# A transformer with two mixtures of experts: each expert row carries its landing place, and each block scatters its outputs home

## The edit

Each row of `xall` gets four more elements; the first is the number of the row in `ys` where its output belongs, and the scatter into `xs` carries it along. Rows of padding carry numbers of a trash part of `ys` (`c_trash`). After each block GpSimd scatters the block's outputs with these numbers straight to their tokens' places in `ys`; plain loads of 2 or 3 tiles bring them to `back`. The second pick of layer 0 has a copy of its rows with its own numbers. `b2` is loaded to all partitions, and the evacuation of a block adds the expert's row of it; the bias products are gone. `xb` is a ring of 4 buffers, `yb` one of 2. The loops over blocks on the engines are unrolled.

```diff
 BLK = 128
 PICKS = (2, 1)
+DW = D + 4
+XRING, YRING = 4, 2
+LANDINGS = max(PICKS) * TILES * RP
+GROUPS = [range(0, 2), range(2, 5), range(5, 8), range(8, TILES)]
 
 BLOCKS = [(k * T - EXPERTS) // BLK + EXPERTS for k in PICKS]
...
 
         h = sb("h", [R, TILES, D])
-        xall = sb("xall", [R, TILES, D])
+        xall = sb("xall", [RP, TILES, max(PICKS), DW])
+        b2 = sb("b2", [BLK, EXPERTS, D])
         stats_all = sb("stats_all", [R, TILES, 6])
         means = sb("means", [R, TILES, 2])
...
         slot = sb("slot", [R, 2, TILES], I32)
         weight = sb("weight", [R, 2, TILES])
-        back = Room(w2_room.whole).take([R, 2, TILES, D])
-
-        xb = sb("xb", [BLK, D])
+        back = Room(w2_room.whole).take([RP, 2, TILES, D])
+
+        xb = [sb(f"xb_{p}", [BLK, DW]) for p in range(XRING)]
         xbT = sb("xbT", [KD + 1, 2, BLK])
 
...
         room = Room(scratch[0][:])
         hbT = room.take([128, FB, BLK])
-        yb = room.take([BLK, D])
+        yb = [room.take([BLK, D]) for _ in range(YRING)]
 
         def slots(name, shape, dt=F32):
...
         ones_set, tops_set = sem("ones_set"), sem("tops_set")
         fold_mm, folded, sinks_set, tail_cleared = (sem(x) for x in ("fold_mm", "folded", "sinks_set", "tail_cleared"))
-        M = [sems("logit_done gates_shifted gates_exp gates_done gatesT_mm gatesT_done bias_mm bias_added keep_done slots_mm "
-                  "experts_found slots_done scattered x_turned xbT_done up_mm gelu_done h_turned hbT_done down_mm "
+        M = [sems("logit_done gates_shifted gates_exp gates_done keep_done slots_mm "
+                  "rows_ready experts_found slots_done scattered x_turned xbT_done up_mm gelu_done h_turned hbT_done down_mm "
                   "y_evac h_done", f"_m{l}") for l in range(2)]
         w_in = [sem(f"w_in_{l}") for l in range(2)]
-        xb_in = [sem(f"xb_in_{l}") for l in range(2)]
-        y_stored = [sem(f"y_stored_{l}") for l in range(2)]
-        back_in = [sem(f"back_in_{t}") for t in range(TILES)]
+        xb_in = [[sem(f"xb_in_{l}_{p}") for p in range(XRING)] for l in range(2)]
+        y_stored = [[sem(f"y_stored_{l}_{p}") for p in range(YRING)] for l in range(2)]
+        back_in = [[sem(f"back_in_{g}_{j}") for j in range(2)] for g in range(len(GROUPS))]
+        rowof_in = sem("rowof_in")
         var_known, roots_done = sem("var_known"), sem("roots_done")
         zero_set, zero_filled = sem("zero_set"), sem("zero_filled")
...
         pool_step = sem("pool_step")
         out_done = sem("out_done")
-        xs = [nc.dram_tensor(f"xs{l}", (BLOCKS[l] * BLK, D), F32, kind="Internal").ap() for l in range(2)]
-        ys = [nc.dram_tensor(f"ys{l}", (BLOCKS[l] * BLK, D), F32, kind="Internal").ap() for l in range(2)]
-        backs = [16 * PICKS[0], 16 * (PICKS[0] + PICKS[1])]
+        xs = [nc.dram_tensor(f"xs{l}", (BLOCKS[l] * BLK, DW), F32, kind="Internal").ap() for l in range(2)]
+        ys = [nc.dram_tensor(f"ys{l}", (LANDINGS + BLOCKS[l] * BLK, D), F32, kind="Internal").ap() for l in range(2)]
 
         block = ctx.enter_context(nc.Block())
...
                 (w["shift"][:], a[f"shift{l}"]), (w["proj"][0:KD], a[f"proj{l}"].rearrange("(c p) n -> p c n", p=KD)),
                 (w["proj"][KD:KD + 1, 0], a[f"bproj{l}"]),
-                (w["gate"][:], a[f"gate{l}"].rearrange("(c p) n -> p c n", p=KD)),
-                (w["b2"][:], a[f"b2_{l}"])]
+                (w["gate"][:], a[f"gate{l}"].rearrange("(c p) n -> p c n", p=KD))]
         rest_loads += [(gain2[:], a["gain2"]), (shift2[:], a["shift2"]), (ropecos[:], a["c_cos"]),
                        (ropesin[:], a["c_sin"]), (sinks[:], a["sinks"]),
...
                        (blockno[:], a["c_blockno"])]
         FIRST_IN, TOK_IN, ATTN_IN, REST_IN = (16 * len(x) for x in (first_loads, tok_loads, attn_loads, rest_loads))
+
+        def load_landed(eng, l, j):
+
+            for p in range(YRING):
+                eng.wait_ge(y_stored[l][p], 16 * ((BLOCKS[l] - p + YRING - 1) // YRING))
+            landed = ys[l][j * TILES * RP:(j + 1) * TILES * RP].rearrange("(t p) d -> p t d", p=RP)
+            for g, tiles in enumerate(GROUPS):
+                at = slice(tiles[0], tiles[-1] + 1)
+                eng.dma_start(back[:, j, at], landed[:, at]).then_inc(back_in[g][j], 16)
 
         @block.sync
...
 
 
+            sp.dma_start(xall[:, :, :, D:DW], a["c_rowof"]).then_inc(rowof_in, 16)
             sp.wait_ge(zero_set, 1)
             for l in range(2):
-                sp.dma_start(xs[l].rearrange("(b p) d -> p b d", p=BLK),
-                             xb[:].unsqueeze(1).to_broadcast((BLK, BLOCKS[l], D))).then_inc(zero_filled, 16)
+                blank = xs[l].rearrange("(b p) d -> p b d", p=BLK)
+                sp.dma_start(blank[:, :, 0:D], xb[0][:, 0:D].unsqueeze(1).to_broadcast((BLK, BLOCKS[l], D))
+                             ).then_inc(zero_filled, 16)
+                sp.dma_start(blank[:, :, D:DW], a["c_trash"][:, 0:BLOCKS[l]]).then_inc(zero_filled, 16)
+                padded = ys[l][0:PICKS[l] * TILES * RP].rearrange("(t p) d -> t p d", p=RP)
+                sp.dma_start(padded[:, R], xb[0][0:PICKS[l] * TILES, 0:D]).then_inc(zero_filled, 16)
+                for j in range(PICKS[l]):
+                    sp.dma_start(padded[(j + 1) * TILES - 1, TAIL:R], xb[0][0:R - TAIL, 0:D]).then_inc(zero_filled, 16)
 
             def load_w1(l):
...
                     sp.dma_start(w2[:, b], a[f"w2_{l}"][:, b * 128:(b + 1) * 128, :].rearrange("e p n -> p e n")
                                  ).then_inc(w_in[l], 16)
+                sp.dma_start(b2[:], a[f"b2_{l}"].partition_broadcast(BLK)).then_inc(w_in[l], 16)
 
             def load_block(l, b):
-                at = slice(b * BLK, (b + 1) * BLK) if isinstance(b, int) else bass.ds(b * BLK, BLK)
-                if not isinstance(b, int) or b:
-                    sp.wait_ge(M[l]["x_turned"], b)
-                sp.dma_start(xb[:], xs[l][at, :]).then_inc(xb_in[l], 16)
-
-            def store_block(l, b):
-                at = slice(b * BLK, (b + 1) * BLK) if isinstance(b, int) else bass.ds(b * BLK, BLK)
-                sp.wait_ge(M[l]["y_evac"], Y_CREDIT + b + 1)
-                sp.dma_start(ys[l][at, :], yb[:]).then_inc(y_stored[l], 16)
+                if b >= XRING:
+                    last = b - XRING
+                    sp.wait_ge(M[l]["x_turned"], last + 1)
+                    sp.wait_ge(y_stored[l][last % YRING], 16 * (last // YRING + 1))
+                sp.dma_start(xb[b % XRING][:], xs[l][b * BLK:(b + 1) * BLK, :]).then_inc(xb_in[l][b % XRING], 16)
 
             def blocks(l):
-                n = BLOCKS[l]
                 sp.wait_ge(M[l]["scattered"], 16 * PICKS[l] * TILES)
-                for b in range(3):
+                for b in range(BLOCKS[l]):
                     load_block(l, b)
-                with sp.Fori(0, n - 3) as b:
-                    load_block(l, b + 3)
-                    store_block(l, b)
-                for b in range(n - 3, n):
-                    store_block(l, b)
+                load_landed(sp, l, 0)
 
 
...
                 act.wait_ge(m["gates_shifted"], 1)
                 nc.scalar.activation(gates[:], gates[:], ACT.Exp).then_inc(m["gates_exp"], 1)
-                with act.Fori(0, BLOCKS[l]) as b:
+                for b in range(BLOCKS[l]):
                     for half in range(2):
                         act.wait_ge(m["up_mm"], b * 2 + (half + 1))
                         nc.scalar.activation(hb[:, half * HALF:(half + 1) * HALF], ps[0][:, half, 0:HALF], ACT.Gelu
                                              ).then_inc(m["gelu_done"], 1)
+                if PICKS[l] == 2:
+                    load_landed(act, l, 1)
 
             for p in range(2):
...
                         if l == 0:
                             pool.wait_ge(L["y_done"], k + 1)
-                            nc.gpsimd.tensor_tensor(hrow(t - 2, n), hrow(t - 2, n), tile_of(xall, t - 2, n), ALU.add
+                            nc.gpsimd.tensor_tensor(hrow(t - 2, n), hrow(t - 2, n), xrow(t - 2, n), ALU.add
                                                     ).then_inc(L["h_added"], 1)
                         kept_roots([(p, t - 2, n, k)], L, 1)
...
                 m = M[l]
                 pool.wait_ge(m["slots_done"], 1)
-                pool.wait_ge(zero_filled, 32)
-                pool.wait_ge(L["normed2"], (l + 1) * TILES)
-                for t in range(TILES):
-                    for j in range(PICKS[l]):
+                pool.wait_ge(zero_filled, 16 * 9)
+                pool.wait_ge(rowof_in, 16)
+                for j in range(PICKS[l]):
+                    pool.wait_ge(m["rows_ready"], TILES * (j + 1))
+                    for t in range(TILES):
                         at = bass.IndirectOffsetOnAxis(ap=slot[0:rows(t), j, t:t + 1], axis=0)
-                        nc.gpsimd.indirect_dma_start(out=xs[l], out_offset=at, in_=xall[0:rows(t), t, :],
```

(104 more changed lines are left out.)

4 lines of the change are left out of this document (removed).

## The computation

```python
# layer 0: top 2 of 8
top_logits, top_idx = jax.lax.top_k(xn @ gate_w, 2)
top_gates = jax.nn.softmax(top_logits, axis=-1)
gates = jnp.zeros((T, 8)).at[jnp.arange(T)[:, None], top_idx].set(top_gates)
h = jax.nn.gelu(jnp.einsum('td,edh->teh', xn, w1) + b1, approximate=False)
y = jnp.einsum('teh,ehd->ted', h, w2) + b2
x = x + jnp.einsum('ted,te->td', y, gates)
# layer 1: the best of 8, weighed with its probability
probs = jax.nn.softmax(xt @ Ws + bs, axis=-1)
routes, prob_max = jnp.argmax(probs, axis=-1), jnp.max(probs, axis=-1)
h = jax.nn.gelu(jnp.einsum('td,edf->etf', xt, W1) + b1[:, None, :], approximate=False)
y = jnp.einsum('etf,efd->etd', h, W2) + b2[:, None, :]
x = x + jnp.take_along_axis(y, routes[None, :, None], axis=0)[0] * prob_max[:, None]
```

## Where the time went without the edit

| what | value |
|---|---|
| time, median of 3 (lowest to highest) | 802.39 us (800.03 to 806.75) |
| the profiled execution: its time, its span | 807.42 us, 805.7 us |
| TensorE matmuls busy | 590.5 us (73%) |
| VectorE / ScalarE / GpSimd busy | 354.5 / 203.7 / 190.3 us |
| 256 to 312 us, routing and scatter of rows, layer 0 | TensorE busy 21.76 of 56 us, GpSimd 28.61, granted clock 0.50 |
| 320 to 462 us, blocks of layer 0 | TensorE busy 141.18 of 142 us, granted clock 0.98 |
| 463 to 512 us, gathers of layer 0 | GpSimd busy 31.97 of 49 us, TensorE 4.24 |
| 640 to 670 us, routing and scatter of rows, layer 1 | TensorE busy 15.39 of 30 us, granted clock 0.50 |
| 684 to 770 us, blocks of layer 1 | TensorE busy 85.52 of 86 us, granted clock 1.00 |
| 776 to 806 us, gathers of layer 1 and the end | GpSimd busy 15.14 of 30 us, VectorE 4.61 |
| layer 1: last evacuation ends, last gather lands | 775.83 us, 799.12 us |
| gathers: from one issue to the next | 1.68 us |
| layer 0: VectorE's wait ahead of the logits | 9.17 us |
| issue to landing, median | rows of a block 1.9 us, store of a block 1.6 us, scatter 4.1 us, gather 4.4 us |

### Its profile

One profiled execution on the slowest core, in us unless ns is written; L12 is line 12 of the kernel. 1 busy time (PEld: TensorE's weight loads), 2 busy tenths in 40 slices (PEclk: granted clock), 3 DMA queues, 4 the chain that ended last, 5 costly groups with the idle time before them and its releaser, 6 DMA issues.

```text
span 805.7 us, 12444 instructions
## 1 busy us (share of the span) xinstructions
PE 590.5 (73%) x4318; PEld 455.0 (56%) x4319; DVE 354.5 (44%) x891; ACT 203.7 (25%) x342; POOL 190.3 (24%) x187
## 2 busy tenths in 40 slices
PE   3888888689987521999999920379997753999940
PEld 2577777357765420778777710247775641778730
DVE  4656674436763610334333333346874351332311
ACT  2011111034443200434443300023442200444400
POOL 2034442101111284000000068313442043000034
PEclk9988885699996555999999975667997555999985
DMA  9999210330000021111111012690000011111113
GB/s 221 249 276 232 71 43 0 111 125 2 2 2 0 8 52 43 30 35 39 34 34 39 28 38 51 152 298 33 2 2 2 1 23 34 34 39 34 34 30 78
DMA packets 50404, 51.58 MB, mean 64 GB/s; under 512 B 11903, under 2 KB 43172, under 8 KB 50366
## 3 DMA queue, kind: packets, MB, share of 16 engines
q1 hardware_dynamic: 40384, 40.34, 18.7%
q0 software_dynamic: 8448, 5.59, 3.2%
q10 hardware_dynamic: 1536, 5.16, 2.1%
HBM read 38.85 MB, written 12.09 MB: 63 GB/s over the span
## 4 chain that ended last, share of the span: by engine, by line
PE 64%; POOL 12%; DMA 7%; DVE 7%; issue 5%; ACT 2%; SPq 1%; POOLq 0%; DVEq 0%; ACTq 0%
PE pm L1172 29%; PE PS L1172 24%; PE pm L1175 6%; PE PS L1175 5%; POOL w L664 5%; POOL xs L657 5%; DMA w<-in_wsh 3%; DMA w<-in_x 1%; DMA xs<-xall,slot 1%; DMA w<-ys,slot 1%; ACT xnT L444 1%; DVE tops L852 1%; POOL small L589 1%; DMA xb<-xs 0%; ACT e_store L496 0%
## 5 line engine op out<-in xcount | busy, mean ns | idle before, releaser
L1172 PE MATMUL PS<-w,xbT 97*128 (+1 forms) x344 | 123.0, 500 | 1.9 <-DVE xbT L1066 0.9
L664 POOL DMA_INDIRECT w<-ys,slot x33 | 46.6, 1412 | 269.8 <-DMA ys<-scratch 260.3
L549 ACT ACTIVATE e_store<-PS 128x384 f32<-128x384 f32 x86 | 42.3, 491 | 219.7 <-PE PS L1172 219.7
L1172 PE MATMUL pm<-w,scratch 128*128 x516 | 91.1, 326 | 2.3 <-DVE scratch L1071 2.3
L1172 PEld LDWEIGHTS PS<-w,xbT 97*128 97x128 f32 (+1 forms) x344 | 63.9, 196 | 39.8 <-issue 6.8
L1172 PEld LDWEIGHTS pm<-w,scratch 128*128 128x128 f32 x516 | 82.9, 190 | 3.3 <-issue 2.7
L1175 PE MATMUL pm<-ident,xn 111*96 111x111 f32 (+1 forms) x66 | 15.2, 324 | 66.2 <-DVE xn L815 48.9
L1172 PE MATMUL pm<-qkv,xnT 97*111 97x384 f32 (+7 forms) x176 | 58.8, 470 | 5.1 <-ACT xnT L444 3.8
L657 POOL DMA_INDIRECT xs<-xall,slot x33 | 44.9, 1362 | 54.8 <-DVE slot L1017 45.3
L549 ACT ACT_TABLE_LOAD x43 | 55.2, 1283 | 0.7
L1066 DVE TENSOR_SCALAR xbT<-pm,gain,shift 96x128 f32<-96x128 f32 x52 | 18.8, 402 | 79.0 <-PE pm L1175 79.0
(11 more groups left out here) (171 smaller groups left out, 1002.3 us busy)
## 6 DMA issues: line engine op xcount, KB each, us to landing
w<-in_w SPq DMA_DIRECT2D x4, 2304.0 KB
w<-in_w SPq DMA_DIRECT2D x12, 768.0 KB
w<-in_x ACTq DMA_DIRECT2D x12, 420.0 KB, 7.5
xb<-xs SPq DMA_DIRECT2D x43, 96.0 KB, 1.9
ys<-scratch SPq DMA_DIRECT2D x43, 96.0 KB, 1.6
w<-in_wsh SPq DMA_DIRECT2D x5, 720.0 KB, 15.1
xs<-xb SPq DMA_DIRECT2D x1, 2496.0 KB, 9.4
xs<-xb SPq DMA_DIRECT2D x1, 1632.0 KB, 18.4
```

The source lines that it names most:

```text
L549: nc.scalar.activation(hb[:, half * HALF:(half + 1) * HALF], ps[0][:, half, 0:HALF], ACT.Gelu).then_inc(m["gelu_done"], 1)
L664: nc.gpsimd.indirect_dma_start(out=back[0:rows(t), j, t, :], out_offset=None, in_=ys[l], in_offset=at).then_inc(back_in[t], 16)
L1172: return nc.tensor.matmul(dst, lhsT, rhs, start=first, stop=last, skip_group_check=True)
```

## Timing with the edit

The edit saved 5.5% of the run time.

| what | before | after |
|---|---|---|
| time, median of 10 runs each (lowest to highest) | 806.45 us (800.03 to 813.26) | 773.6 us (758.99 to 781.57) |
| profiled execution, span | 805.7 us | 774.4 us |

The ratio is 0.9454, with a 95% interval of 0.9378 to 0.9531: faster.

A forecast was written before the change was run, and what follows sets the result against it. TensorE was taken to bound the blocks, and gathers, issued by GpSimd each 1.68 us, the stretches behind them. From 802 us, -22 in layer 0 and -11 in layer 1 make 769; with 2 for slips 771, range 761 to 789.

The forecast's parts named there:

- The path behind the blocks: Last evacuation to next stage: scatter and plain loads replace gathers; layer 0 23 us for 45.3, layer 1 11 us less.
- The ring: Row buffers in the blocks: load b waits for scatter b-4 to land; some 7.4 us fit into 8.0, block length kept.
- The 2 us for slips: Allowance of 2 us in the blocks, because the wait for a landed scatter fits only by little.
- The way to the other side: Scatter beside busy VectorE lands 3 us later: 39 blocks grow by 47 us, 816 us; slower by over 1%: 0.05.
- The bias counts for nothing: Bias products run beside the scatters of rows, which last longer, so removing them gains nothing.
- The copies of rows count for nothing: Copies of rows fall into 9 us in which VectorE waits for logits, so they cost nothing.
- The sum: Whole kernel: 802 less 33 us for both layers' ends makes 769; forecast 771 us.

## Looking back

### Why the prediction was right

The main cause of the 5.5% is that the gathers left the end of each layer. With the gathers alone put back in the new kernel the time was 815.87 us, beside 810.05 for the kernel before in the same rounds and 774.95 for the new kernel with only the bias products put back (shortest runs: 806.76, 800.71 and 768.89). In the traces the two read-outs, from a layer's last evacuation to the next stage or the end, became 25.4 and 13.0 us shorter.

- **The path behind the blocks.** The prediction put the read-out of layer 0 at 23 us in place of 45.3, a gain of 22, and found a gain of 11 in layer 1. Measured were 20.3 us, a gain of 25.4, and a gain of 13.0. (From start to start, as it is counted here, the old stretch is 45.7 us.) The mechanism holds. One term was mis-sized: the scatter of the last block was put at 4.62 us, the landing of a scatter of 111 rows, and took 2.33. The combining of a tile was put at 1.3 us and took 1.17, which is 1.5 us less for 11 tiles; the evacuation and the step to the scatter, 0.63 us, were left out of the sum, and the first plain load, put at 3 us, took 3.19.
- **The ring.** The prediction found that the load of rows of block b waits for the landing of the scatter of block b-4, and that some 7.4 us must fit into 8.0. This loop must fit between an evacuation and the turn of rows two passes later. The wait is real: with three buffers in place of four the kernel took 906.59 us, 3.8 us more for each of 37 blocks. The need was sized too high, by the same term: 2.33 us landing, 1.95 load and half a microsecond of steps make about 4.8 us. The block kept its 5.41 us, and it kept it too when scatters of 111 rows landed after 4.2 us.
- **The 2 us for slips.** They were not needed: the blocks took 0.4 and 0.1 us more than before.
- **The way to the other side.** It supposed that a scatter beside a busy VectorE lands 3 us late. The 43 block scatters landed after a median of 2.3 us with VectorE busy for 47.35 of 127 us in the same stretch. Even the scatters of 111 rows, 4.2 us, left the blocks at their length.
- **The bias counts for nothing.** With the bias products put back the kernel took 774.95 us, beside 773.6, and no stretch of its trace differs from the new kernel's by more than 0.3 us. The products end over 20 us ahead of the last scatter of rows.
- **The copies of rows count for nothing.** The prediction put them into the wait of VectorE ahead of the logits, 9.17 us in the kernel before. In the new kernel they are there and the wait is 7.08 us; from the start of the norms to the logits it is 12.44 us in both kernels:

```profile
265.43 1.94 DVE L954 COPY xall<-xall 111x192 f32<-111x192 f32 x11
...
274.46 0.31 DVE L961 TENSOR_TENSOR logits<-pm,bs 111x80 f32<-111x80 f32 x2 [7.08 <-PE pm L1178]
```

- **The sum.** The prediction said 771 us from a base of 802; measured were 773.6 from a base of 806.45, which is 32.9 us less where 33 before slips and 31 with them were counted. That the agreement is so close is partly luck. The read-outs gave 38.4 us, 5.4 more than the 33 of the sum, and the stretch between the layers 1.8. In the profiled execution 8.5 us went the other way ahead of the first load of rows, a term that the prediction did not have. Without it the stretches make 39.7 us less, by which the estimate is 0.951 of the time before; the ratio of 0.9454, with its interval of 0.9378 to 0.9531, agrees with that.

These 8.5 us are not shown to belong to the change. They arise ahead of the experts of layer 0, and 7.5 of them in two passes of the attention there. These are the starts of three passes in the kernel before, then in the kernel after:

```profile
169.58 1.55 DVE L852 TENSOR_REDUCE tops<-PS 111x12 f32<-111x1332 f32 x1 [0.97 <-PE PS L1172]
176.09 1.55 DVE L852 TENSOR_REDUCE tops<-PS 111x12 f32<-111x1332 f32 x1 [1.42 <-PE PS L1172]
182.61 1.55 DVE L852 TENSOR_REDUCE tops<-PS 111x12 f32<-111x1332 f32 x1 [1.42 <-PE PS L1172]
```

```profile
170.78 1.55 DVE L859 TENSOR_REDUCE tops<-PS 111x12 f32<-111x1332 f32 x1 [1.60 <-PE PS L1178]
181.05 1.54 DVE L859 TENSOR_REDUCE tops<-PS 111x12 f32<-111x1332 f32 x1 [1.74 <-PE PS L1178]
191.30 1.55 DVE L859 TENSOR_REDUCE tops<-PS 111x12 f32<-111x1332 f32 x1 [1.72 <-PE PS L1178]
```

A pass takes 6.5 us before and 10.3 us after. The granted clock of this stretch goes with it in every kernel that was profiled:

| kernel | granted clock, 170 to 190 us | the two passes | first load of rows |
|---|---|---|---|
| before | 1.00 | 13.0 us | 316.7 us |
| after | 0.50 | 20.5 us | 325.2 us |
| after, gathers put back | 1.00 | 13.0 us | 318.2 us |
| after, bias put back | 0.58 | 20.6 us | 325.1 us |
| after, three buffers of rows | 1.00 | 13.0 us | 314.2 us |
| after, block scatters of 111 rows | 0.83 | 15.7 us | 323.4 us |

The kernels with the gathers put back and with three buffers have the same work as the new kernel up to the first load of rows, and they are there at most 1.6 us later than the kernel before, or earlier. So the small transfers at the start that write numbers for the padding rows do not cost these microseconds by themselves. The window of the kernel after, and that of the kernel with the gathers put back (window, length, then busy us and count of PE, PEld, DVE, ACT, POOL, then the granted clock, DMA share and GB/s):

```profile
170.00:190.00 20.00, 18.37 (x146) 12.59 (x142) 7.28 (x12) 4.91 (x8) 0.00 (x0) 0.50 0.00 1
```

```profile
170.00:190.00 20.00, 17.46 (x248) 12.61 (x252) 11.49 (x22) 8.05 (x14) 0.00 (x0) 1.00 0.06 22
```

Both are busy for about 18 of 20 us, but the second gets 248 matmuls done and the first 146. How often the new kernel falls on either side, and what decides it, stays open, with one profile of each; its times, 758.99 to 781.57 us, are spread by over twice this much. The mean granted clock of a run goes with them: 0.837 in the run of 758.99 us and 0.805 in that of 781.57 us.

### What to carry to other kernels

When a stage can write its results where they will be read, a per-row transfer that overlaps the computation replaces many of them behind it; what it gains is read from the stretch between the last result and the next stage, not from the engine's busy time, which hardly changed here (GpSimd 190.3 to 184.5 us). Such a write-back ties the reuse of its index buffer to its landing: write down the loop from buffer to landing to buffer, and count the buffers from its length. Here some 4.8 us had to fit; with four buffers there were 8.0 us for it, with three 2.6 (8.0 less a block of 5.41), and three cost 133 us. Size a transfer's landing from one with the same number of rows. And look for a changed clock in stretches that the change does not touch, before the difference of two times is put down to it.

### What the runs showed of the hardware that was not expected

- An indirect transfer of 128 rows of 768 bytes took 0.96 us to issue and 2.3 us to land, one of 111 rows 1.35 and 4.2 us. The larger one is the cheaper. The section "Anatomy of one DMA — SWDGE (gpsimd) path" of the page "DMA: Bandwidth & Descriptors" of the Trainium skill fits a transfer issued from GpSimd with 2.0 us and its bytes at 436 GB/s; by that the estimate is 2.2 us for 98,304 bytes, and also for the 85,248 of 111 rows. The 2.3 us of the 128 rows agree with it, the 4.2 us of the 111 rows do not, and here the measurement decides.
- A TensorE that waited in each block lost more than the wait: with three buffers of rows the granted clock fell from 1.00 to between 0.79 and 0.87, and single passes of the loop took 8.13 us with a down product of 2.23 us, and 9.79 us (411.69 to 421.48) with one of 3.91 us.
- The same work ahead of the experts ended up to 11 us apart between profiles (first load of rows at 314.2 us with three buffers of rows, 325.2 with four). Between 170 and 190 us the granted clock was 1.00 in the one and 0.50 in the other, with TensorE busy for 17.9 and 18.4 of 20 us, and a pass of the attention took 6.5 and 10.3 us.
